# Making queries and denominators between the second quarter's maximum pair and the first value products

## The chip, the cores and the metric

The kernel runs on one core of a Trainium2 chip. The core has five engines that run side by side and meet only at semaphores: TensorE (PE, matrix products, with its weight loads shown as PEld), VectorE (DVE), ScalarE (ACT), GpSimd (POOL), and SyncE (SP), which here only issues DMA transfers. The metric is the device time of one execution in microseconds; the median of three runs is compared.

## The reference

Two transformer layers over 2048 tokens of width 128. The first holds a chunked linear memory with 16 heads of 8 dimensions and a mixture of 8 experts of which each token takes 2. The second holds the attention that this change is about (16 query heads of 64 dimensions, one shared key and value head), and a feed-forward of width 512.

```python
q = (x @ Wq + bq).reshape(B, S, H, DK)      # H = 16 heads, DK = 64
k = x @ Wk + bk                             # one key head
v = x @ Wv + bv                             # one value head
scores = jnp.einsum('bshd,btd->bhst', q, k) / np.sqrt(DK)
w = jax.nn.softmax(scores, axis=-1)
out = jnp.einsum('bhst,btd->bshd', w, v).reshape(B, S, H * DV)
return out @ Wo + bo
```

The result is x + attention(layernorm(x)), and then the feed-forward on top. Since the maximum of a row of scores is subtracted before the exponential, a head needs the maximum of each of its query rows before its first exponential.

## The kernel before, in words

The attention takes the queries in 4 blocks ("turns") of 512 and each block through 16 heads: 64 heads in a row, numbered c, which take some 18 us each from about 470 to 1635 us of the span. Each engine has its own hand-written order of work, a function `head(turn, c)`; the engines are tied together by counting semaphores alone, so an instruction that waits holds up all that stands behind it on its engine.

PE's work for one head is interleaved for three heads at once.

- **Scores of head c**, 8 steps of 256 keys by 512 queries, two steps to a quarter: `scores` for the even step of a quarter (it ends with a product of `minus_max` and ones, L1406) and `scores_high` and `scores_low` for the odd one. Products are of 16-bit halves: `khl`, `klh` for keys, `qhh`, `qlow` for queries (L1384). For an odd step ACT first writes the negative row maxima into the PSUM banks (`place_max`, L683), and `scores_high` waits for that; the even step needs `minus_max` itself.
- **Maxima of the next heads**: `max_pair(c+1, i)` for i = 4 to 7 and `max_pair(c+2, i)` for i = 0 to 3, two coarse products each (L1430), all into the same two PSUM banks. DVE reduces each pair (`pair_max`, L1036), and the next pair waits for that (`mx_free`). After pair 7 of a head DVE takes the row maximum (L1044). SP then writes it to DRAM and, when that has landed, reads it back spread over 128 partitions as `minus_max` (L355, L357), and ACT places it for that head's step 1.
- **Values**: `weigh_values(c, g)`, four quarters of probabilities by values (L1443), the last quarter of head c within head c + 1. Since one PSUM bank holds the sum, `weigh_values(c, 0)` waits until DVE has taken the sum of head c - 1 out (`osum`, L1057), after ACT has copied the other half (`save_output`, L689).
- **Queries** of heads c + 2 and c + 3, made in each even head c (`make_queries`, L1477, into PSUM bank SM). ACT copies them to 16 bits (`save_query`, L664, twice), DVE takes what is lost in the rounding (`low_query`, L1049, twice, between its reductions of pairs 6 and 7), and SP copies each to the other 64 partitions (`double_query`, `double_low`).
- **Denominators** of head c - 1 (`denominators`, L1450, also into bank SM): one sum over the partitions of POOL's running sums of probabilities (`acc`, L529), which DVE adds up (L1066).

In an even head the order on PE is, for the parts that matter here: step 0, step 1, pair 4, **queries**, last value quarter of the head before, pair 5, steps 2 and 3, pair 6, first value quarter, pair 7, steps 4 and 5, pair 0 of head c + 2 and so on, to **denominators** and pair 3 at the end. In an odd head the order is the same without queries.

Of the kernel before, what the change touches and what calls it, by code (L numbers as in the profile page):

```python
# [14 lines left out]
NB = 4  # L15
BT = T // NB
TPB = NT // NB
HEADS = 16
# [20 lines left out]
GROUP = 8  # L39
# [22 lines left out]
def build(nc, io, out):  # L62
    with ExitStack() as ctx:
# [186 lines left out]
        def closing(turn):  # L250

            return isinstance(turn, int) and turn == NB - 1
# [320 lines left out]
        def _(act):  # L573
# [87 lines left out]
            def save_query(turn, c):  # L661

                act.wait_ge(q_psum, turn * (HEADS // 2) + c // 2 + 1)
                nc.scalar.activation(qhh[0:DK, c % RING, :], ps[head_rows(c), SM, :], ACT.Identity,  # L664
                                     bias=bq[:, c % HEADS:c % HEADS + 1]).then_inc(qh_ready, 1)

            def exp_step(turn, c, j):
                act.wait_ge(st_ready, turn * (HEADS * STEPS) + c * STEPS + j + 1)
                if c > 0:

                    act.wait_ge(pv_done, turn * (HEADS * QUADS) + (c - 1) * QUADS + j // 2 + 1)
                    act.wait_ge(pool_acc, turn * (HEADS * ADDS) + (c - 1) * ADDS + max(1, j))
                nc.scalar.activation(pr[:, j, :, :], ps[:, 2 * (j % 2):2 * (j % 2) + 2, :],  # L673
                                     ACT.Exp).then_inc(p_ready, 1)

            def place_max(turn, c, j):


                if j == 1:
                    act.wait_ge(minus_in[c % 2], turn * (8 * HEADS) + 16 * (c // 2 + 1))  # L680
                if j > 1 or c > 0:
                    act.wait_ge(p_ready, turn * (HEADS * STEPS) + c * STEPS + j - 1)
                nc.scalar.activation(ps[:, 2:4, :], minus_max[:, c % 2, :].unsqueeze(1).broadcast_to([P, 2, BT]),  # L683
                                     ACT.Copy, scale=MSPLIT).then_inc(placed, 1)
# [19 lines left out]
            def head(turn, c):  # L704
                after = follow(turn, c)
                group = turn * 2 + c // GROUP - 1
                exp_step(turn, c, 0)
                exp_step(turn, c, 1)
                place_max(turn, c, 3)
                if c % 2 == 0 and after > 1:  # L710
                    save_query(turn, c + 2)
                    save_query(turn, c + 3)
                if c > 0:
                    save_output(turn, c - 1)
                exp_step(turn, c, 2)
                exp_step(turn, c, 3)
                place_max(turn, c, 5)
                exp_step(turn, c, 4)
                exp_step(turn, c, 5)
                place_max(turn, c, 7)  # L720
                if closing(turn) and 1 <= c % GROUP < NB:
                    normalise(c % GROUP - 1)
                if closing(turn) and 2 <= c % GROUP <= NB:
                    copy_xnT(4, c % GROUP - 2, SM)
                if c >= GROUP and c % GROUP == 6:
                    save_outT(group)
                exp_step(turn, c, 6)
                exp_step(turn, c, 7)
                if after:
                    place_max(turn, c + 1, 1)  # L730
# [35 lines left out]
        def _(dve):  # L766
# [315 lines left out]
            def head(turn, c):  # L1082
                after = follow(turn, c)
                i = c % GROUP
                earlier_group = turn * 2 + c // GROUP - 1
                parity = (c // GROUP - 1) % 2
                if after:
                    pair_max(turn, c + 1, 4)
                    pair_max(turn, c + 1, 5)
                if c > 0:  # L1090
                    add_output(turn, c - 1)
                if after:
                    pair_max(turn, c + 1, 6)
                if c % 2 == 0 and after > 1:
                    low_query(turn, c + 2)
                    low_query(turn, c + 3)
                if after:
                    pair_max(turn, c + 1, 7)
                    row_max(turn, c + 1)
                if after > 1:  # L1100
                    pair_max(turn, c + 2, 0)
                if c >= GROUP and i == GROUP - 1:
                    add_group(earlier_group, parity, turn + (c // GROUP - 1) // 2)
                if after > 1:
                    pair_max(turn, c + 2, 1)
                if closing(turn) and i < NB - 1:
                    dve.wait_ge(wo_added, ALL // GROUP - 2 + FREE["wo_added"])
                    tile_stats(i)
                if after > 1:
                    pair_max(turn, c + 2, 2)  # L1110
                if c > 0:
                    add_denominators(turn, c - 1)
                if after > 1:
                    pair_max(turn, c + 2, 3)
                if c >= GROUP and i == 0:
                    invert(earlier_group)
                if closing(turn) and i < NB - 1:
                    gather_stats(4, i)
# [45 lines left out]
        def _(pe):  # L1164
# [315 lines left out]
            def head(turn, c):  # L1480
                after = follow(turn, c)
                i = c % GROUP
                group, parity = turn * 2 + c // GROUP - 1, (c // GROUP - 1) % 2
                makes = c % 2 == 0 and after > 1

                scores(turn, c, 0)
                scores_high(turn, c, 1)
                scores_low(turn, c, 1)
                if after:
                    max_pair(turn, c + 1, 4)  # L1490
                if makes:
                    if c > 1:
                        pe.wait_ge(den_added, turn * HEADS + c - 1)
                    make_queries(c + 2, turn + (c + 2) // HEADS)
                if c > 0:
                    weigh_values(turn, c - 1, QUADS - 1)
                if after:
                    max_pair(turn, c + 1, 5)

                scores(turn, c, 2)  # L1500
                scores_high(turn, c, 3)
                scores_low(turn, c, 3)
                if after:
                    max_pair(turn, c + 1, 6)
                weigh_values(turn, c, 0)
                if after:
                    max_pair(turn, c + 1, 7)

                scores(turn, c, 4)
                scores_high(turn, c, 5)  # L1510
                scores_low(turn, c, 5)
                if after > 1:
                    max_pair(turn, c + 2, 0)
                if c >= GROUP and i >= 2 + PAIRS:
                    if makes:
                        pe.wait_ge(ql_ready, turn * HEADS + c + 4)
                    pe.wait_ge(den_added, turn * HEADS + c - 1)
                    if i == 2 + PAIRS:
                        project_group(group, parity)
                    else:  # L1520
                        turn_group(group)
                if closing(turn) and 2 <= i <= NB:
                    if makes:
                        pe.wait_ge(ql_ready, turn * HEADS + c + 4)
                    pe.wait_ge(den_added, turn * HEADS + c - 1)
                    transpose_xn(4, i - 2, SM)
                weigh_values(turn, c, 1)
                if after > 1:
                    max_pair(turn, c + 2, 1)

                scores(turn, c, 6)
                scores_high(turn, c, 7)
                scores_low(turn, c, 7)
                if after > 1:
                    max_pair(turn, c + 2, 2)
                weigh_values(turn, c, 2)
                if makes:
                    pe.wait_ge(ql_ready, turn * HEADS + c + 4)
                elif c > 1:
                    pe.wait_ge(den_added, turn * HEADS + c - 1)  # L1540
                elif c == 1:
                    pe.wait_ge(ql_ready, 4)
                if closing(turn) and 2 <= i <= NB:
                    pe.wait_ge(xnT_ready, 3 * NB + i - 1)
                if c >= GROUP and i == 2 + PAIRS:
                    pe.wait_ge(ot_ready, group + 1)
                if c >= GROUP and i == GROUP - 1:
                    pe.wait_ge(wo_added, group + 1 + FREE["wo_added"])
                if c > 0:
                    denominators(turn, c - 1)  # L1550
                if after > 1:
                    max_pair(turn, c + 2, 3)
# [121 lines left out]
```

## Time and profile before

| | |
|---|---|
| median of 3 runs | 1674.71 us (1672.4 to 1678.31) |
| profiled execution | 1678.39 us, of which 1676.7 us is the span |
| PE busy | 1562.2 us, 93% of the span |
| POOL busy | 1277.7 us, 76% |
| DVE busy | 1062.4 us, 63% |
| ACT busy | 950.4 us, 57% |

Busy shares are read stage by stage, since the first 470 us are another kind of work. An idle time in brackets at the end of a row is the time in which the engine stood still before that instruction, with the line that ended the wait. The matmuls of a group overlap, so what one group takes is read from the start of it to the start of the next.

### The profile page before, as it was taken

To read this page: it belongs to the slowest core of one execution; us is meant where nothing else is said; L and a number is where in the kernel's file an instruction comes from. 1 tells how busy PE (TensorE), PEld (TensorE's weight loads), DVE (VectorE), ACT (ScalarE), POOL (GpSimd) and SP (SyncE) were. 2 spreads that over 40 slices of the span, in tenths; PEclk is the share of its full clock that TensorE was granted. 3 is DMA by queue.
4 is the path that set the end of the run, shared out by engine and by line. 5 is a ranking of instruction groups with operands and counts; after the bars stand their busy time and mean duration, and the time that the engine had idled before them with its cause. 6 is when DMAs were issued, how large, how long until landed. Compare 5 with 4: busy or idle time off the path is not lost.

```text
span 1676.7 us, 30316 instructions
## 1 busy us (share of the span) xinstructions
PE 1562.2 (93%) x11936; PEld 720.0 (43%) x11936; DVE 1062.4 (63%) x1582; ACT 950.4 (57%) x1149; POOL 1277.7 (76%) x668
## 2 busy tenths in 40 slices
PE   3899997999799999999999999999999999999998
PEld 2798875666333333333333333333333333333336
DVE  6996555656666666666656666666666566677622
ACT  4000103222377777767767776776767667677762
POOL 4895232121289999998999998999899989989991
PEclk8999998999599999999999999999999999999999
DMA  2101110000101111112101111211111111112100
GB/s 77 42 20 30 39 47 1 29 19 10 23 17 17 16 39 17 15 16 42 17 14 34 20 15 16 43 17 14 28 24 17 13 42 17 17 14 38 14 7 26
DMA packets 61073, 40.31 MB, mean 24 GB/s; under 512 B 28720, under 2 KB 56080, under 8 KB 60944
## 3 DMA queue, kind: packets, MB, share of 16 engines
q1 hardware_dynamic: 60512, 38.30, 13.1%
q8 instruction: 91, 1.49, 0.4%
q14 instruction: 38, 0.31, 0.1%
q10 hardware_dynamic: 432, 0.21, 0.0%
HBM read 25.19 MB, written 4.37 MB: 18 GB/s over the span
## 4 chain that ended last, share of the span: by engine, by line
PE 62%; DVE 22%; DMA 11%; ACT 3%; issue 3%; POOL 0%; SPq 0%; DVEq 0%; ACTq 0%
PE ps L1443 20%; DVE cmax L1036 11%; PE ps L1384 9%; PE ps L1430 6%; DMA minus_max<-maxima 5%; DMA maxima<-m 5%; PE ps L1306 3%; DVE osum L1057 3%; PE ps L1256 2%; DVE qlow L1049 2%; PE ps L1198 2%; PE ps L1477 2%; PE ps L1463 2%; PE ps L1450 2%; ACT ps L683 1%
## 5 line engine op out<-in xcount | busy, mean ns | idle before, releaser
L529 POOL TENSOR_TENSOR acc<-acc,pr 128x1024 f32<-128x1024 f32 x382 | 899.4, 2355 | 81.7 <-ACT pr L673 36.1
L1036 DVE TENSOR_REDUCE cmax<-ps 128x1 f32<-128x1024 f32 x512 | 626.4, 1224 | 336.2 <-PE ps L1430 331.7
L673 ACT ACTIVATE pr<-ps 128x1024 f32<-128x1024 f32 x512 | 497.6, 1021 | 222.1 <-PE ps L1406 213.1
L1443 PE MATMUL ps<-pr,vt 128*64 128x512 f32 x2048 | 496.4, 604 | 25.5 <-DVE osum L1057 25.5
L683 ACT ACTIVATE ps<-minus_max 128x1024 f32<-128x1024 f16 x256 | 263.2, 1028 | 96.5 <-DMA minus_max<-maxima 89.7
L1384 PE MATMUL ps<-qhh,khl 64*128 64x512 f16 x1024 | 306.6, 377 | 8.1 <-ACT ps L683 7.2
L1384 PE MATMUL ps<-qhh,klh 64*128 64x512 f16 x1024 | 302.3, 377 | 0.0
L1443 PEld LDWEIGHTS ps<-pr,vt 128*64 128x64 f32 x2048 | 129.7, 136 | 252.7 <-issue 182.3
L1430 PE MATMUL ps<-khh,qhh 64*128 64x512 f16 x1024 | 206.9, 399 | 18.6 <-DVE cmax L1036 18.6
L1384 PE MATMUL ps<-qlow,klh 64*128 64x512 f16 x512 | 193.0, 377 | 0.0
L1384 PE MATMUL ps<-qlow,khl 64*128 64x512 f16 x512 | 193.0, 377 | 0.0
L1430 PEld LDWEIGHTS ps<-khh,qhh 64*128 64x128 f16 x1024 | 59.9, 110 | 267.5 <-DVE cmax L1036 175.9
L529 POOL TENSOR_TENSOR acc<-pr 128x1024 f32<-128x1024 f32 x64 | 150.6, 2353 | 10.2 <-ACT pr L673 10.1
L1384 PEld LDWEIGHTS ps<-qhh,khl 64*128 64x128 f16 x1024 | 97.7, 99 | 55.5 <-ACT ps L683 27.1
L1384 PEld LDWEIGHTS ps<-qhh,klh 64*128 64x128 f16 x1024 | 97.6, 99 | 54.3 <-issue 0.6
L1406 PE MATMUL ps<-minus_max,ones 64*128 64x512 f16 x512 | 97.7, 377 | 3.6 <-DMA minus_max<-maxima 3.6
L630 ACT ACTIVATE act<-ps 128x512 f32<-128x512 f32 x64 | 38.1, 596 | 104.5 <-PE ps L1315 99.6
L481 POOL TENSOR_TENSOR ew<-ew,wscale 128x512 f32<-128x512 f32 x8 | 8.3, 1039 | 93.3 <-DMA ew<-in_ew 93.3
L473 POOL TENSOR_TENSOR amat<-amat,eye 128x256 f32<-128x256 f32 x32 | 23.2, 724 | 68.9 <-DVE amat L898 68.9
L1384 PEld LDWEIGHTS ps<-qlow,khl 64*128 64x128 f16 x512 | 48.2, 94 | 60.3 <-issue 0.6
L456 POOL TENSOR_TENSOR qprod<-ukk,qdots 128x1024 f32<-128x1024 f32 (+7 forms) x44 | 63.1, 1461 | 14.0 <-DVE qdots L872 14.0
L1306 PE MATMUL ps<-ew,hidT 128*128 128x128 f32 x512 | 66.0, 284 | 6.2 <-DVE hidT L938 4.3
(182 smaller groups left out, 1875.2 us busy)
## 6 DMA issues: line engine op xcount, KB each, us to landing
minus_max<-maxima SPq DMA_DIRECT2D x64, 128.0 KB, 4.0
share<-inverses SPq DMA_DIRECT2D x14, 512.0 KB, 6.0
qhh<-qhh SPq DMA_DIRECT2D x64, 64.0 KB, 1.9
qlow<-qlow SPq DMA_DIRECT2D x64, 64.0 KB, 1.9
scratch<-ukk SPq DMA_DIRECT2D x32, 96.0 KB, 2.0
sub<-scratch SPq DMA_DIRECT2D x64, 48.0 KB, 1.9
ew<-in_ew SPq DMA_DIRECT2D x24, 128.0 KB, 2.1
x<-in_x SPq DMA_DIRECT2D x4, 256.0 KB, 6.3
```

The source lines that it names most:

```text
L456: last = nc.gpsimd.tensor_tensor(qprod[:, n % QSLOTS, 0:s1 - s0, a, :].rearrange("p s (h d) -> p s h d", d=DH), ukk[:, s0:s1, a, :].rearra ...
L529: nc.gpsimd.tensor_tensor(acc[:, c % 2, :, :], first, pr[:, j, :, :], ALU.add).then_inc(pool_acc, 1)
L630: nc.scalar.activation(act1[:, n % 2, :], bank(2 * (n % 2)), ACT.Silu, scale=1.0 / WSCALE).then_inc(act1_ready, 1)
L673: nc.scalar.activation(pr[:, j, :, :], ps[:, 2 * (j % 2):2 * (j % 2) + 2, :], ACT.Exp).then_inc(p_ready, 1)
L683: nc.scalar.activation(ps[:, 2:4, :], minus_max[:, c % 2, :].unsqueeze(1).broadcast_to([P, 2, BT]), ACT.Copy, scale=MSPLIT).then_inc(place ...
L1036: V.tensor_reduce(cmax[:, c % 2, i // 2, i % 2:i % 2 + 1], ps[:, at:at + 2, :].rearrange("p b c -> p (b c)"), AX.X, ALU.max).then_inc(mx_f ...
L1057: V.tensor_tensor(own, ps[DK:2 * DK, OB, :], own, ALU.add).then_inc(o_added, 1)
L1306: last = mm(ps[:, dst, t * P:(t + 1) * P], hidT[:, b % 2, j, t * P:(t + 1) * P], ew2[:, s, j, :], start=(j == 0), stop=(j == HID // P - 1))
L1384: done = mm(bank(at + a), keys[a][half, cols], queries[half, c % RING, :], start=first, stop=last, skip_group_check=placed)
L1406: last = mm(bank(a), ones16[half, :], minus_max[half, c % 2, :], start=False, stop=True)
L1430: last = mm(bank(at + a), qhh[half, c % RING, :].rearrange("d (p t) -> d t p", t=TPB)[:, i // 2, :], khh[half, m * BT:(m + 1) * BT], start ...
L1443: last = mm(ps[DK * a:DK * (a + 1), OB, :], vt[:, t, :], pr[:, t // 2, a, :], start=(t < 2), stop=(t >= KT - 2))
```

## The change

In an even head, the queries move on PE from behind pair 4 to behind pair 6, ahead of the first value quarter. With them ACT's two copies of the queries (`save_query`) move from ahead of `save_output`, behind the placement for step 3, to behind the placement for step 5. In an odd head, the denominators of the head before move on PE from the end of the head to behind pair 6, again ahead of the first value quarter, and DVE's addition of them (`add_denominators`) moves from ahead of pair 3's reduction to ahead of pair 7's. Even heads keep their denominators at the end. Waits go along with the work they guard. No instruction of arithmetic is added or taken away.

```diff
@@ ScalarE, head @@
                 place_max(turn, c, 3)
-                if c % 2 == 0 and after > 1:
-                    save_query(turn, c + 2)
-                    save_query(turn, c + 3)
                 if c > 0:
                     save_output(turn, c - 1)
                 exp_step(turn, c, 2)
                 exp_step(turn, c, 3)
                 place_max(turn, c, 5)
+                if c % 2 == 0 and after > 1:
+                    save_query(turn, c + 2)
+                    save_query(turn, c + 3)
@@ VectorE, head @@
                     pair_max(turn, c + 1, 6)
+                if c % 2 == 1:
+                    add_denominators(turn, c - 1)
                 if c % 2 == 0 and after > 1:
                     low_query(turn, c + 2)
                     low_query(turn, c + 3)
...
-                if c > 0:
+                if c > 0 and c % 2 == 0:
                     add_denominators(turn, c - 1)
@@ TensorE, head @@
                     max_pair(turn, c + 1, 4)
-                if makes:
-                    if c > 1:
-                        pe.wait_ge(den_added, turn * HEADS + c - 1)
-                    make_queries(c + 2, turn + (c + 2) // HEADS)
                 if c > 0:
                     weigh_values(turn, c - 1, QUADS - 1)
...
                     max_pair(turn, c + 1, 6)
+                if makes:
+                    if c >= GROUP and i == 0:
+                        pe.wait_ge(wo_added, group + FREE["wo_added"])
+                    if closing(turn) and i == NB:
+                        pe.wait_ge(xnT_ready, 3 * NB + i - 2)
+                    if c > 1:
+                        pe.wait_ge(den_added, turn * HEADS + c - 1)
+                    make_queries(c + 2, turn + (c + 2) // HEADS)
+                if c % 2 == 1:
+                    if c == 1:
+                        pe.wait_ge(ql_ready, 4)
+                    else:
+                        pe.wait_ge(den_added, turn * HEADS + c - 1)
+                    denominators(turn, c - 1)
                 weigh_values(turn, c, 0)
...
-                if c > 0:
+                if c > 0 and c % 2 == 0:
+                    if makes:
+                        pe.wait_ge(ql_ready, turn * HEADS + c + 4)
...
                     denominators(turn, c - 1)
```

On PE in an even head of the second turn, before, around the queries (`xnT,wq`); `khh,qhh` is a pair of maxima, `pr,vt` a value quarter:

```order
L1384 MATMUL ps<-qlow,klh 128x512
L1430 MATMUL ps<-khh,qhh 128x512 x2
L1477 MATMUL ps<-xnT,wq 128x512
L1443 MATMUL ps<-pr,vt 64x512 x4
L1430 MATMUL ps<-khh,qhh 128x512 x2
```

The same head in the changed kernel, whose PE lines are numbered two higher, at the place where the queries stand now, one pair and one quarter of scores later:

```order
L1386 MATMUL ps<-qlow,klh 128x512
L1432 MATMUL ps<-khh,qhh 128x512 x2
L1479 MATMUL ps<-xnT,wq 128x512
L1445 MATMUL ps<-pr,vt 64x512 x4
L1432 MATMUL ps<-khh,qhh 128x512 x2
```

The value quarter behind the queries was the last one of the head before; now it is the first one of the head itself.

On ACT in an even head, before, from the placement for step 3 to the one for step 7 (`qhh` are the copies of queries, `osum` is `save_output`, `pr` are exponentials):

```order
L683 ACTIVATE ps<-minus_max 128x1024
L664 ACTIVATE qhh<-ps,bq 64x512 x2
L689 ACTIVATE osum<-ps 64x512
L673 ACTIVATE pr<-ps 128x1024 x2
L683 ACTIVATE ps<-minus_max 128x1024
L673 ACTIVATE pr<-ps 128x1024 x2
L683 ACTIVATE ps<-minus_max 128x1024
```

And in the changed kernel:

```order
L683 ACTIVATE ps<-minus_max 128x1024
L689 ACTIVATE osum<-ps 64x512
L673 ACTIVATE pr<-ps 128x1024 x2
L683 ACTIVATE ps<-minus_max 128x1024
L664 ACTIVATE qhh<-ps,bq 64x512 x2
L673 ACTIVATE pr<-ps 128x1024 x2
L683 ACTIVATE ps<-minus_max 128x1024
```

The two copies now come after the second quarter's two exponentials and the placement for step 5. DVE's order in even heads is unchanged: pair 6, the two low passes, pair 7.

On PE at the end of an odd head, before (`acc,onehot` are the denominators):

```order
L1384 MATMUL ps<-qlow,klh 128x512
L1430 MATMUL ps<-khh,qhh 128x512 x2
L1443 MATMUL ps<-pr,vt 64x512 x4
L1450 MATMUL ps<-acc,onehot 32x128 x8
L1430 MATMUL ps<-khh,qhh 128x512 x2
```

And in the middle of an odd head of the changed kernel:

```order
L1386 MATMUL ps<-qlow,klh 128x512
L1432 MATMUL ps<-khh,qhh 128x512 x2
L1452 MATMUL ps<-acc,onehot 32x128 x8
L1445 MATMUL ps<-pr,vt 64x512 x4
L1432 MATMUL ps<-khh,qhh 128x512 x2
```

They stood behind the third value quarter, ahead of pair 3 of head c + 2; they stand now ahead of the first value quarter, and so ahead of pair 7 of head c + 1.

## Rows read from the trace of the kernel before

**Rows 1.** The page: the span, and the chain that ended last by engine.
```profile
span 1676.7 us, 30316 instructions
PE 62%; DVE 22%; DMA 11%; ACT 3%; issue 3%; POOL 0%; SPq 0%; DVEq 0%; ACTq 0%
```

**Rows 2.** Waits, 480 to 1620 us: waiter, releaser, us in total, times, longest.
```profile
PE ps L1443 <- DVE osum L1057: 25.3, 62, 0.4
ACT ps L683 <- DMA minus_max<-maxima: 83.7, 55, 4.1
PEld ps L1384 <- ACT ps L683: 26.2, 46, 1.0
```

**Rows 3.** Timeline of PE, an even head: start, us, engine, line, idle before.
```profile
931.08 0.39 PE L1384 MATMUL ps<-qhh,khl 64*128 64x512 f16 x1 [0.64 <-ACT ps L683]
...
931.74 0.38 PE L1430 MATMUL ps<-khh,qhh 64*128 64x512 f16 x2
932.05 1.13 PE L1477 MATMUL ps<-xnT,wq 128*128 128x512 f32 x2
933.10 1.94 PE L1443 MATMUL ps<-pr,vt 128*64 128x512 f32 x8
934.97 0.41 PE L1430 MATMUL ps<-khh,qhh 64*128 64x512 f16 x2
...
936.73 0.38 PE L1430 MATMUL ps<-khh,qhh 64*128 64x512 f16 x2
937.52 1.94 PE L1443 MATMUL ps<-pr,vt 128*64 128x512 f32 x8 [0.41 <-DVE osum L1057]
...
941.59 0.41 PE L1430 MATMUL ps<-khh,qhh 64*128 64x512 f16 x2 [0.28 <-DVE cmax L1036]
```

**Rows 4.** Critical chain around that head: start, us, what.
```profile
922.52 3.96 DMA maxima<-m
...
926.50 3.47 DMA minus_max<-maxima
...
940.22 1.24 DVE cmax L1036
```

**Rows 5.** Timeline of ACT, the same even head.
```profile
933.00 1.03 ACT L683 ACTIVATE ps<-minus_max 128x1024 f32<-128x1024 f16 x1
933.96 1.38 ACT L664 ACTIVATE qhh<-ps,bq 64x512 f16<-64x512 f32 x2
...
936.28 1.94 ACT L673 ACTIVATE pr<-ps 128x1024 f32<-128x1024 f32 x2 [0.33 <-PE ps L1406]
938.25 1.03 ACT L683 ACTIVATE ps<-minus_max 128x1024 f32<-128x1024 f16 x1
```

**Rows 6.** Timeline of DVE, the same even head.
```profile
938.66 1.53 DVE L1049 SCALAR_TENSOR_TENSOR qlow<-ps,bq,qhh 64x512 f16<-64x512 f32 x2
```

**Rows 7.** Timeline of PE, the end of an odd head.
```profile
911.70 0.64 PE L1450 MATMUL ps<-acc,onehot 128*32 128x128 f32 x16
912.28 0.41 PE L1430 MATMUL ps<-khh,qhh 64*128 64x512 f16 x2
```

**Rows 8.** Timeline of ACT and PE, the latest head with time to spare.
```profile
1559.30 1.03 ACT L683 ACTIVATE ps<-minus_max 128x1024 f32<-128x1024 f16 x1 [0.46 <-DMA minus_max<-maxima]
1560.91 0.38 PE L1384 MATMUL ps<-qhh,khl 64*128 64x512 f16 x1
```

**Rows 9.** Timeline of POOL and PE, the middle of an odd head.
```profile
989.90 2.35 POOL L529 TENSOR_TENSOR acc<-pr 128x1024 f32<-128x1024 f32 x1
989.99 0.38 PE L1430 MATMUL ps<-khh,qhh 64*128 64x512 f16 x2
```

**Rows 10.** The page's DMA issues: median us from issue to landing.
```profile
qhh<-qhh SPq DMA_DIRECT2D x64, 64.0 KB, 1.9
```

**Rows 11.** Timeline of PE, and a stretch's busy times, PEclk, DMA share, GB/s.
```profile
1374.44 0.39 PE L1406 MATMUL ps<-minus_max,ones 64*128 64x512 f16 x2 [1.83 <-DMA minus_max<-maxima]
1375.00:1380.00 5.00, 4.50 (x14) 1.30 (x16) 1.23 (x1) 4.62 (x6) 3.17 (x2) 0.66 0.00 0
```

More of the change, by code:

```diff
@@ L1516, in head @@
                         pe.wait_ge(ql_ready, turn * HEADS + c + 4)
-                    pe.wait_ge(den_added, turn * HEADS + c - 1)
+                    pe.wait_ge(den_added, turn * HEADS + c - 1 + c % 2)
                     if i == 2 + PAIRS:
@@ L1524, in head @@
                         pe.wait_ge(ql_ready, turn * HEADS + c + 4)
-                    pe.wait_ge(den_added, turn * HEADS + c - 1)
+                    pe.wait_ge(den_added, turn * HEADS + c - 1 + c % 2)
                     transpose_xn(4, i - 2, SM)
@@ L1536, in head @@
                 weigh_values(turn, c, 2)
[L1537 to L1548, printed above, removed]
-                if c > 0:
+                if c > 0 and c % 2 == 0:
+                    if makes:
+                        pe.wait_ge(ql_ready, turn * HEADS + c + 4)
+                    if closing(turn) and 2 <= i <= NB:
+                        pe.wait_ge(xnT_ready, 3 * NB + i - 1)
+                    if c >= GROUP and i == 2 + PAIRS:
+                        pe.wait_ge(ot_ready, group + 1)
                     denominators(turn, c - 1)
```

## The prediction

> **What bounds the kernel now.** I read the page's chain first: 62% of the span runs through PE, but 22% through DVE and 11% through DMA [rows 1]. An engine that is 93% busy and yet leaves a third of the chain to others is one side of a loop. The waits of the attention name the partners. PE stands still before the first value quarter of every head until DVE has taken out `osum`: 62 times, 25.3 us [rows 2]. That is the gap the change fills. ACT waits for `minus_max` from DMA before the placement for step 1 in 55 of the heads, and PE's weight loader then waits for a placement 46 times [rows 2].
>
> The timelines of one even head and the odd one before it put these together. When pair 7 has been reduced, the row maximum goes out to DRAM (3.96 us in this head) and comes back (3.47 us) [rows 4], ACT places it (1.03 us [rows 5]), and only then may PE start step 1 of the next head. At 931.08 it had stood still 0.64 us for that [rows 3]. So each head is a ring: step 1, pair 7, its reduction, two transfers, placement, step 1 of the next. What PE does between its pair 7 and the next step 1 lies beside the transfers. The question for each edit is therefore on which side of pair 7 it stands.
>
> **Even heads, part by part.** Without the queries behind pair 4, everything from there is earlier by 933.10 - 932.05 = 1.05 us [rows 3]: pair 5 at 933.92, pair 6 at 935.68. From a pair to the fp32 work behind it passes 932.05 - 931.74 = 0.31, so the queries start at 935.99 and the first value quarter at 937.04, against 937.52: PE gains 0.48, since the wait for `osum` is covered (before, 0.79 passed from pair 6 to the quarter, of which 0.31 would have sufficed).
>
> But pair 7 also needs DVE, and DVE does the two low passes first, which need ACT's copies. ACT's second-quarter exponentials follow pair 5 by 936.28 - 934.97 = 1.31, and the placement for step 5 follows it by 938.25 - 934.97 = 3.28 [rows 3, 5]: it starts at 937.20. The next instruction follows a placement by 933.96 - 933.00 = 0.96, and two copies take 1.38 [rows 5]. The copies are done at 938.85 and 939.54. DVE is ready for its low passes at 938.66 - 1.05 = 937.61 and now stands still 1.2 us until 938.85; both take 1.53 [rows 6], so pair 7 is reduced from about 940.42 (with a few hundredths for the semaphore and the next instruction), against 940.22 before [rows 4]. **The even head's ring gets 0.2 us longer, not shorter.** Behind the waiting low passes stands pair 7's reduction, for which the transfers wait, and also PE: pair 0 of head c + 2 would be due at 941.59 - 0.28 - 0.48 = 940.83 [rows 3], but its banks are free only 0.2 us later than before, at 941.79. PE gives back 0.96 us there, all it had gained and 0.2 more, so the figure holds whether the head is bound by PE or by the transfers.
>
> 31 even heads make queries: 31 x 0.2 = +6.2 us. Bounds: if the copies came early enough, DVE would be bound by PE's pair 7, and a head would gain at most the two waits, 0.48 + 0.28 = 0.76, -24 us in all. If the low passes started only when both copies are done (939.54), pair 7 would be 0.9 late, +28 us. I take the step-by-step value, which rests on durations of the same head.
>
> The moved copies also delay SP's doubling of the queries. Issued at 938.85, the first lands 1.9 us later [rows 10], at 940.75; pair 0 needs it at 940.83. That is tight, but pair 0 waits for its banks until 941.79 anyway. The low halves go out as long ahead of the maxima's transfer as before, so I cost the queue at nothing.
>
> **Odd heads, part by part.** The denominators take 912.28 - 911.70 = 0.58 us from start to start [rows 7]. Behind pair 6 they make 0.31 + 0.58 = 0.89 before the first value quarter instead of 0.79: pair 7 and the transfers start 0.10 later. DVE's addition fits into its wait for pair 7. What goes from the end, 0.58 us, is after pair 7, beside the transfers. An odd head bound by the transfers thus loses 0.10; one bound by PE gains 0.48. I read 62 - 46 = 16 heads, some half of them odd, in which the placement kept nothing waiting [rows 2]. The largest reserve is 1560.91 - 1559.30 - 1.03 = 0.58 [rows 8]; taking half of it for each (an estimate), the sum is 31 x 0.10 - 8 x 0.3 = +0.7 us. Bounds: all bound by PE, 31 x -0.48 = -15 us; the whole 0.58 added ahead of pair 7, +18 us.
>
> The denominators now need POOL's running sums some 10 us earlier. At the tightest place that I found, POOL turned to the next head at 989.90, and denominators behind the pair at 989.99 would have started at 990.30 [rows 9]. In the changed kernel the even heads' second-quarter exponentials, for which POOL waits, come about 1 us earlier, so I expect no wait; as an allowance for places where POOL is later I put 0.3 us in all.
>
> **Sum.** 6.2 + 0.7 + 0.3 = 7.2, less 0.5 for the last head, which is odd and has no transfers behind it: +6.7 us. Against the profiled execution of 1678.4 us (1.7 us of it outside the span), that is 1685.1. This execution was 3.7 us above the median of 1674.7, so the median should become 1681.4 us, 0.4% more.
>
> **The rivals.**
>
> *The gaps are simply filled.* 62 x 0.48 = -30 us, 1645, decided by whether pair 7's reduction follows PE. For it: the gap is in every head. Against it: the low passes stand between. The Trainium skill (Perfetto Trace Analysis, Optimization Strategies) would keep the matmul engine as highly used as possible and work on whatever it waits for; by that alone this is the result. The trace agrees that PE waits there, but not that the time is free. Chance 0.04.
>
> *The odd heads count in full.* If the transfers land early enough, by 0.6 us or more, the odd heads gain 0.48 while the even ones lose 0.2: 31 x -0.28 = -9, 1666. For it: the 16 heads that did not wait. Against it: the 55 waits of ACT for DMA. Chance 0.10.
>
> *No net change.* If each odd head gains 0.2 on average, the two halves cancel: 1674.7. Between the last case and the forecast. Chance 0.14.
>
> *The clock falls.* In heads with slow transfers PE stands still longer by 0.58. After PE had waited 1.83 us for `minus_max` and again for the placement, its granted clock averaged 0.66 in the next 5 us, a stretch of 1.2 GHz in a run otherwise at 2.4, at a cost of 5 x 0.34 = 1.7 us [rows 11]. If six more heads fall so, +10 us on top of the forecast: 1692. Against it: after the stop of 0.64 us at 931.08 the queries went at full speed, 1.05 us from start to start [rows 3]. The Trainium skill (TensorE: Matmul & The Clock Gate, HAM oscillation) tells of a kernel whose bursts were parted by waits for transfers and which went back to the low clock after each; the one dip here agrees with that. Chance 0.18.
>
> **How the numbers follow.** The forecast has 0.54, with a range of its own of 1676 to 1688. About 0.3% (5 us) is what a measurement of this kernel can tell from no change. Slower by more than that, above 1679.7: two thirds of the forecast and all of the clock, 0.36 + 0.18 + 0.01 = 0.55. Faster by more: the first two rivals and a little of the third, 0.13. The same: 0.32. For 8 in 10, the range leaves out the first rival and the ends of the second and the last: 1664 to 1692 us.
>
> **What would show it.** Right: DVE waits before L1049 for ACT's copies, some 1.2 us in 31 heads (about 37 us; before, none); PE's waits for `osum` before L1443 are nearly gone; PE's waits for `cmax` at pair 0 grow to about 1 us in even heads; in odd heads the stop before step 1 grows by some 0.5 us; busy times stay. Wrong in the even heads: low passes that start without a wait, or a pair 7 that is reduced earlier after step 1 than 940.22 - 931.08 = 9.14 us. Wrong in the odd ones: no longer stop at step 1 although the end of the head is shorter. Waits of the denominators for `acc` would show POOL as a bound that I costed too low.

## The result and the profile after

The changed kernel is slightly slower: the ratio to the kernel before is 1.0034 [1.0025, 1.0043], with medians of 1677.35 and 1671.09 us over 42 runs of each. The forecast was +0.4% and 1681.4 us. Of the 4 us between 1681.4 and 1677.35, 3.6 are the kernel before itself: three runs had put its median at 1674.71, and 42 put it at 1671.09. The step itself was forecast at +6.7 us and came out at +5.7 (4.2 to 7.2 by the interval).

The two profiled executions stand the other way round (1672.61 us after, 1678.39 before), each several us from its own median. So I compare waits and steps, not the two spans. The page of the changed kernel, its span and chain:

```profile
span 1670.9 us, 30323 instructions
PE 60%; DVE 13%; DMA 11%; ACT 6%; POOL 5%; issue 5%; SPq 0%; POOLq 0%; DVEq 0%; ACTq 0%
```

Against [rows 1], DVE gives up part of the chain to ACT, POOL and issue, while DMA keeps its 11%. The waits from 480 to 1620 us say what happened (waiter, releaser, us in total, times, longest):

```profile
ACT ps L683 <- DMA minus_max<-maxima: 74.6, 55, 3.0
DVE qlow L1049 <- ACT qhh L664: 38.7, 30, 1.3
PEld ps L1386 <- ACT ps L683: 34.2, 52, 1.0
PE ps L1432 <- DVE cmax L1036: 28.9, 30, 1.0
PE ps L1386 <- ACT ps L683: 13.3, 25, 0.7
PEld ps L1432 <- DMA qhh<-qhh: 10.0, 7, 1.4
PE ps L1452 <- POOL acc L529: 1.3, 1, 1.3
PE ps L1445 <- DVE osum L1057: 0.4, 1, 0.4
```

In the kernel before, the two rows of PE that grew were:

```profile
PE ps L1430 <- DVE cmax L1036: 9.5, 32, 0.8
PE ps L1384 <- ACT ps L683: 6.5, 15, 0.7
```

The wait for `osum` of [rows 2], 25.3 us in 62 heads, is gone but for one. Two others took its place: 28.9 us instead of 9.5 for `cmax` at pair 0, and more stops before step 1, for PE (13.3 us instead of 6.5) and for its weight loader. DVE has a wait that it did not have, before the low passes. The gap was moved, not closed.

The even head that answers to [rows 3], on PE (start, us, engine, line, and in brackets the idle time before):

```profile
930.41 0.39 PE L1386 MATMUL ps<-qhh,khl 64*128 64x512 f16 x1 [0.67 <-ACT ps L683]
...
935.00 0.38 PE L1432 MATMUL ps<-khh,qhh 64*128 64x512 f16 x2
935.32 1.12 PE L1479 MATMUL ps<-xnT,wq 128*128 128x512 f32 x2
936.37 1.94 PE L1445 MATMUL ps<-pr,vt 128*64 128x512 f32 x8
938.24 0.41 PE L1432 MATMUL ps<-khh,qhh 64*128 64x512 f16 x2
...
941.12 0.41 PE L1432 MATMUL ps<-khh,qhh 64*128 64x512 f16 x2 [0.96 <-DVE cmax L1036]
```

And DVE and ACT in the same head, which answer to [rows 4 to 6]:

```profile
938.19 1.53 DVE L1049 SCALAR_TENSOR_TENSOR qlow<-ps,bq,qhh 64x512 f16<-64x512 f32 x2 [1.29 <-ACT qhh L664]
939.75 1.23 DVE L1036 TENSOR_REDUCE cmax<-ps 128x1 f32<-128x1024 f32 x1
```

```profile
936.53 1.03 ACT L683 ACTIVATE ps<-minus_max 128x1024 f32<-128x1024 f16 x1
937.49 1.38 ACT L664 ACTIVATE qhh<-ps,bq 64x512 f16<-64x512 f32 x2
```

PE comes to pair 7 at 938.24, which is 7.83 us after step 1 (930.41). The ring doesn't go by that: the copies start at 937.49, behind the placement, DVE stands still 1.29 us for them, and pair 7 is reduced from 939.75, 9.34 us after step 1. Before, it was 9.14.

### The profile page after: what moved, and what is told of

It is laid out like the page before. It is cut to its first block, busy times and chain, and to the rows that moved or that the text cites. A ratio compares the mean times of both kernels' runs of the same rounds, so it can differ in the third digit from the quotient of the medians.

```text
span 1670.9 us, 30323 instructions
## 1 busy us (share of the span) xinstructions
PE 1552.8 (93%) x11936; PEld 710.5 (43%) x11936; DVE 1058.6 (63%) x1582; ACT 950.2 (57%) x1149; POOL 1278.2 (76%) x668
## 4 chain that ended last, share of the span: by engine, by line
PE 60%; DVE 13%; DMA 11%; ACT 6%; POOL 5%; issue 5%; SPq 0%; POOLq 0%; DVEq 0%; ACTq 0%
PE ps L1445 18%; PE ps L1386 11%; DMA minus_max<-maxima 6%; PE ps L1432 6%; POOL acc L529 5%; DVE cmax L1036 5%; DMA maxima<-m 4%; PE ps L1308 3%; DVE qlow L1049 3%; PE ps L1258 2%; PE ps L1200 2%; PE ps L1452 2%; ACT pr L673 2%; PE ps L1408 2%; ACT ps L683 2%
## 5 line engine op out<-in xcount | busy, mean ns | idle before, releaser
L1445 PEld LDWEIGHTS ps<-pr,vt 128*64 128x64 f32 x2048 | 124.3, 136 | 231.4 <-issue 195.0
L1049 DVE SCALAR_TENSOR_TENSOR qlow<-ps,bq,qhh 64x512 f16<-64x512 f32 x64 | 47.9, 748 | 40.8 <-ACT qhh L664 39.7
```

Source lines behind the costliest of these rows:

```text
L1049: V.scalar_tensor_tensor(qlow[0:DK, c % RING, :], ps[head_rows(c), SM, :], bq[:, c % HEADS:c % HEADS + 1], qhh[0:DK, c % RING, :], ALU.add ...
L1445: last = mm(ps[DK * a:DK * (a + 1), OB, :], vt[:, t, :], pr[:, t // 2, a, :], start=(t < 2), stop=(t >= KT - 2))
```

## The experiments

The runs come from three chips, on which the kernel before takes 1670.52 us (beside e1 to e4), 1684.46 us (beside e5 and e6) and 1682.68 us (beside e9 to e12). So ratios are compared, and times only within one chip.

The following table adds up PE's own stops in the attention, from the view of waits of each kernel's profiled execution (from 480 us to near the attention's end, at 1610 to 1650). "Time" is what the ratio makes of a kernel of 1671 us.

| kernel | `osum` | `cmax` | placement | `minus_max` | `acc` | sum | against before | time |
|---|---|---|---|---|---|---|---|---|
| before | 25.3 | 9.5 | 6.5 | 3.6 | 0 | 44.9 | | |
| the change | 0.4 | 28.9 | 13.3 | 3.0 | 1.3 | 46.9 | +2.0 | +5.7 |
| e1_even_half | 12.6 | 28.9 | 7.2 | 1.6 | 0 | 50.3 | +5.4 | +7.5 |
| e2_odd_half | 12.7 | 9.0 | 14.2 | 7.0 | 2.0 | 44.9 | 0.0 | -0.3 |
| e3_copies_first | 0.4 | 2.0 | 15.0 | 2.7 | 4.9 | 25.0 | -19.9 | -18.5 |
| e4_even_copies_first | 12.9 | 1.8 | 6.2 | 1.0 | 0 | 21.9 | -23.0 | -19.4 |
| e6_copies_moved_alone | 25.3 | 47.4 | 15.5 | 0.7 | 0 | 88.9 | +44.0 | +37.4 |

The sums are single executions, so a few us between the last two columns mean nothing; and e6 ran on another chip than the trace of before that it is set against. How much that can be, e11 shows, the change once more on the third chip: its stops sum up to 59.2 us instead of 46.9, with 24.2 at the placement. The pattern does mean something: what is taken from one column turns up in another, except where the copies come early.

### The two halves apart

`e1_even_half` takes the even heads' part of the change alone, `e2_odd_half` the odd heads' part alone.

```diff
 e1: even heads
-    save_query x2 behind place_max(turn, c, 3)
+    save_query x2 behind place_max(turn, c, 5)
-    make_queries behind max_pair(turn, c + 1, 4)
+    make_queries behind max_pair(turn, c + 1, 6)
 e2: odd heads
-    denominators ahead of max_pair(turn, c + 2, 3)
+    denominators behind max_pair(turn, c + 1, 6)
```

> The even heads of the change alone: queries behind pair 6, ACT's two copies behind the placement for step 5; the denominators of odd heads stand at the end of the head as before. Theory A (the loss is the low passes, which wait for the copies and hold up pair 7): 31 even heads x +0.2 us = +6 us, ratio about 1.0037, DVE waiting about 1.3 us before L1049 in 31 heads, PE about 0.96 us at pair 0. Rival B (the loss comes from the denominators ahead of pair 7 in odd heads): ratio 1.000 or below, since only the gap for osum is filled here (31 x -0.4 = -12 us at best, 0.993). Rival C (the later doubling of the queries is what costs): also slower, but with PE waits for the doubled queries at pair 0 instead of for the reduction.

> The odd heads of the change alone: denominators behind pair 6 on PE, their addition ahead of pair 7's reduction on DVE; the queries and their copies stand as before. Theory A: 31 x +0.1 us less what heads bound by PE get back, +0.7 us, ratio 1.0004 (0.999 to 1.002); the stop of PE before step 1 behind odd heads grows by about 0.5 us, as the 0.58 us taken from the end of the head was hidden beside the transfers. Rival B: the whole loss is here, ratio 1.0034. Rival D (the odd heads are bound by PE and gain): 31 x -0.48 = -15 us, ratio 0.991.

Measured: 1.0045 [1.0029, 1.006] for the even half, 0.9998 [0.9983, 1.0013] for the odd one, with medians of 1678.76 and 1672.02 us against 1670.52. The even half alone shows the wait of the low passes, word for word as the whole change does:

```profile
DVE qlow L1049 <- ACT qhh L664: 38.7, 30, 1.3
PE ps L1430 <- DVE cmax L1036: 28.9, 30, 1.0
PE ps L1443 <- DVE osum L1057: 12.6, 31, 0.4
```

The odd half has no such wait. It loses half of the wait for `osum` and gets it back at the placement (6.5 us before, 14.2 now) and at `minus_max`:

```profile
PE ps L1386 <- ACT ps L683: 14.2, 31, 0.7
PE ps L1445 <- DVE osum L1057: 12.7, 31, 0.4
PE ps L1432 <- DVE cmax L1036: 9.0, 31, 0.5
PE ps L1408 <- DMA minus_max<-maxima: 7.0, 6, 2.3
```

So the loss is the even heads', and the odd heads change nothing that can be measured.

### Where the copies stand on ACT

If the even head's ring is held by DVE, which waits for the copies, then copies ahead of the placement for step 5 must turn the loss into a gain. `e3_copies_first` does that in the changed kernel, `e4_even_copies_first` in the even half alone. `e6_copies_moved_alone` takes the opposite step: the kernel before with nothing moved but the copies.

```diff
 e3, e4
                 exp_step(turn, c, 3)
+                if c % 2 == 0 and after > 1:
+                    save_query(turn, c + 2)
+                    save_query(turn, c + 3)
                 place_max(turn, c, 5)
-                if c % 2 == 0 and after > 1:
-                    save_query(turn, c + 2)
-                    save_query(turn, c + 3)
```

> The whole change, but ACT makes its two copies of the queries ahead of the placement for step 5 instead of behind it (0.96 us earlier). Theory A: the copies then start 3.28 us after pair 5, the low passes at about 4.0 instead of 4.97, pair 7's reduction at about 5.55 instead of 6.5 after pair 5, and the even head's ring is 0.76 us shorter than before: 31 x -0.76 = -23 us, of which POOL, which takes 18.35 us per head in a third of the heads, may keep some: ratio 0.986 to 0.991 against before. Rivals B and C: the place of the copies matters little, ratio 1.00 to 1.0034; by C it helps by about the third of the heads in which PE's loader waits for the doubled queries, 7 x 1.4 us at most (0.998).

> The even half with ACT's copies ahead of the placement for step 5, the denominators of odd heads at the end as before. Theory A: as the run with the whole change and early copies, and 31 x 0.1 us better where the odd head is bound by the transfers, about 0.5 to 3 us: ratio 0.985 to 0.990. If the odd half helps once the even heads are shorter (rival D), this is slower than that run by up to 15 us.

> The kernel before, with only ACT's two copies of the queries moved behind the placement for step 5; PE's order and DVE's order are those of before. Theory A: the low passes start 4.97 us after pair 5 instead of 3.69, pair 7 is reduced 1.25 us later after step 1 of an even head, and nothing is gained on PE: 31 x 1.25 = +39 us, ratio 1.023. Rival: if the ring through pair 7 did not bind, PE's own wait at pair 0 would grow by the same 1.25, so both agree on the time; only where the copies are not what the low passes wait for is the ratio 1.00.

Measured: 0.9889 [0.9865, 0.9914] for e3, 0.9884 [0.9862, 0.9906] for e4, and 1.0224 [1.0205, 1.0242] for e6. With the copies one placement earlier on ACT, the same order on PE makes the kernel 18.5 us faster than before instead of 5.7 us slower (e3 against the change). In e4, the even head again, DVE and ACT:

```profile
925.30 1.53 DVE L1049 SCALAR_TENSOR_TENSOR qlow<-ps,bq,qhh 64x512 f16<-64x512 f32 x2 [0.29 <-ACT qhh L664]
926.86 1.23 DVE L1036 TENSOR_REDUCE cmax<-ps 128x1 f32<-128x1024 f32 x1
```

```profile
924.59 1.39 ACT L664 ACTIVATE qhh<-ps,bq 64x512 f16<-64x512 f32 x2
925.88 1.01 ACT L683 ACTIVATE ps<-minus_max 128x1024 f32<-128x1024 f16 x1
```

Step 1 of this head starts at 918.52 in the chain of e4:

```profile
918.52 0.82 PE ps L1384 x6
```

So pair 7 is reduced 926.86 - 918.52 = 8.34 us after step 1: 0.80 less than before, 1.00 less than in the change. Of the wait at the low passes 0.29 is left. 31 x 0.80 would be 25 us, and 19 came. Part of what is missing I put down to POOL, which in e4 has no stop in the last seven heads, from 1481 to 1605 us, as it has none before from 1510 to 1634; but no run takes that apart.

e6 shows that the copies' place alone does harm: ACT's copies late and PE's queries early leave DVE the same wait as in the change, with no time gained on PE against it.

```profile
DVE qlow L1049 <- ACT qhh L664: 38.7, 30, 1.3
PE ps L1430 <- DVE cmax L1036: 47.4, 31, 1.5
PE ps L1443 <- DVE osum L1057: 25.3, 62, 0.4
```

e4 is the best of the kernels whose output is the reference's; e3, which moves the odd heads' denominators too, is as fast within its interval. e4 leaves 12.9 us of the waits for `osum` standing and e3 0.4, so filling the odd heads' gaps brings nothing here either.

### What the end of an odd head is worth

The odd half takes 0.58 us from the end of a head. The forecast called nearly all of that hidden beside the transfers. `e5_filler_odd_end` and `e12_filler_again` put it back into the changed kernel as products of constants that nobody uses; `e11_change_again` runs the change itself beside e12.

```diff
                     max_pair(turn, c + 2, 2)
                 weigh_values(turn, c, 2)
...
+                if c % 2 == 1:
...
+                    for k in range(2):
+                        for r in range(P // QW):
+                            mm(ps[r * QW:(r + 1) * QW, SM, 0:P], onehot[:, c % GROUP, :], ident[:, :], ...)
```

The dots stand for the denominators of even heads and for waits on semaphores.

> The whole change, with products of constants of the denominators' shape and number (8 products, 0.58 us from start to start in the trace of before) put at the end of each odd head, where the denominators stood before; their result is read by nobody. Theory A (the end of an odd head lies beside the transfers of the next head's maxima, and the change left PE a stop of about 0.7 us there): the extra work costs next to nothing, 32 x 0.05 us = 2 us at most, 1.0034 to 1.005 against before, and PE's stops before step 1 shrink again. Rival D (odd heads are bound by PE): 32 x 0.58 = +18 us, ratio 1.014.

> The change itself once more, as the base for the next run on the same chip: 1.0034 against before (1.0025 to 1.0043). On a chip whose transfers are slower, somewhat more of the odd heads are bound by them and the ratio may rise to 1.005.

> The change with 0.58 us of products of constants at the end of each odd head, on the same chip as the change itself. Theory A: at most 2 us more than the change beside it, ratio of the two 1.000 to 1.001, up to 1.003 where the transfers of this chip are quick; rival D: 18 us more, 1.011.

Measured: 1.0065 [1.0042, 1.0088] for e5, 1.0048 [1.0031, 1.0064] for e11, 1.0085 [1.0067, 1.0103] for e12. On the same chip the filler costs 1696.68 - 1691.22 = 5.5 us of the 32 x 0.58 = 18.6 us that it adds, more than I had allowed. Roughly 13 us lie beside the transfers, a third of the time does not. The difference of the two ratios, 0.0037, is about one and a half times what the intervals together leave open (0.0025), so that third is an estimate. The stops of PE give the same size by another way. The placement's row in e11 and then in e12:

```profile
PE ps L1386 <- ACT ps L683: 24.2, 47, 0.7
```

```profile
PE ps L1386 <- ACT ps L683: 14.3, 37, 0.7
```

With the wait for `minus_max` (4.8 us in e11, 1.6 in e12) and the one for `acc` (0.8 and 0.4), 13.5 us of stops vanish under the filler, and 18.6 - 13.5 = 5.1 us are left to be paid.

### The odd heads without the write of the maxima

If the transfers are what swallows the odd heads' gain, then it must appear where they are short. e9 is the kernel before, and e10 the odd half, both without the write of the row maxima to DRAM after the first head; `minus_max` is read back at once, with the first head's values. The queries are scaled to a hundredth so that exponentials stay small. The outputs of these two are not the reference's. The same pair without the scaling (e7, e8) gave no time.

```diff
                 sp.wait_ge(rowmax_ready, turn * HEADS + c + 1)
-                sp.dma_start(maxima..., m16[:, :]).then_inc(max_out, 16)
-                sp.wait_ge(max_out, turn * (16 * HEADS) + 16 * (c + 1))
+                if turn * HEADS + c == 0:
+                    sp.dma_start(maxima..., m16[:, :]).then_inc(max_out, 16)
+                    sp.wait_ge(max_out, 16)
                 sp.dma_start(minus_max[:, c % 2, :], ...)
...
```

Left out here are the scaling and DVE's wait for the write, which goes with it.

> The kernel before, without the transfer that writes the row maxima to DRAM for heads after the first, and with the queries scaled to a hundredth, so that the exponentials stay near 1 with the maxima of head 0 that every head then reads: the output is not the reference's, all other work is done. The ring of each head is shorter by the write, about 2.8 us. Theory A: the heads are then bound by PE and DVE, some 0.4 us less per pair of heads and none of the slow writes: ratio 0.989 to 0.995 against before. It is the base for the next run.

> The odd half of the change with the same transfer left out and the same scaled queries. Theory A: with the transfers no longer the bound, the odd half gains what it promised, 0.48 us per odd head, 15 us less than the run before it (ratio of the two 0.991), unless POOL's sums come too late for the denominators, which may keep up to half of it (0.995). Rival (the move is worth nothing whatever bounds the head): the same time as the run before it.

Measured: 0.984 [0.9822, 0.9859] for e9 and 0.9818 [0.9801, 0.9836] for e10, 1655.16 and 1651.88 us against 1682.68. Both miss. e9 gains 27 us where I expected at most 18. e10 is only 3.3 us below e9, where 15 had been expected, or 7.5 with POOL in the way. The chains of the two pages, e9 and then e10:

```profile
PE 74%; DVE 21%; issue 3%; ACT 2%; POOL 1%; DMA 0%; SPq 0%; DVEq 0%; ACTq 0%; POOLq 0%
```

```profile
PE 56%; POOL 25%; DVE 13%; issue 4%; ACT 2%; DMA 0%; POOLq 0%; SPq 0%; DVEq 0%; ACTq 0%
```

In both, the transfers are off the chain. In e10 a quarter of it runs through POOL. PE's waits in e9:

```profile
PE ps L1444 <- DVE osum L1058: 24.8, 61, 0.4
PE ps L1431 <- DVE cmax L1037: 10.3, 32, 1.2
```

And in e10:

```profile
PE ps L1446 <- DVE osum L1058: 12.6, 31, 0.4
PE ps L1433 <- DVE cmax L1037: 10.7, 32, 1.1
PE ps L1453 <- POOL acc L530: 8.7, 8, 1.9
```

The odd half takes 24.8 - 12.6 = 12.2 us of PE's stops away. The denominators, which now need POOL's running sums earlier, wait 8.7 us for them. The difference, 3.5 us, is what was measured (3.3). POOL's own timeline in e10 shows why:

```profile
639.55 1.28 POOL L537 TENSOR_TENSOR osum<-share,osum 128x512 f32<-128x512 f32 x1
...
657.91 1.26 POOL L537 TENSOR_TENSOR osum<-share,osum 128x512 f32<-128x512 f32 x1
...
676.25 1.27 POOL L537 TENSOR_TENSOR osum<-share,osum 128x512 f32<-128x512 f32 x1
```

From one to the next are 18.36 and 18.34 us, without an idle time in between. A run of heads that hold such a normalisation cannot go on faster than that, whatever PE gains in them. POOL has the same pace in e9 (from 642.14 to 660.51 and 678.87), but there the denominators come at the end of the head and never wait for `acc`. Shown, then: with the transfers short the odd heads do have a gain of some 12 us on PE, and POOL takes most of it.

## Why the prediction was right, and where it was not

**The even head, the main term.** The wait of DVE before the low passes: 1.2 us in 31 heads, some 37 in all, was forecast; 1.29 at the head looked at, and 38.7 in 30 heads, came. Pair 7 reduced 9.34 us after step 1, forecast and measured. PE's wait at pair 0, 0.96 and 0.96. Of the price, 31 x 0.2 = 6.2 us, e1 makes 7.5 us (4.8 to 10.0 by its interval). That the low passes hold the ring isn't only argued: e4 differs from e1 by the place of the copies alone, and pair 7 is reduced 8.34 us after step 1.

**The odd head, the second term.** +0.7 us was forecast for 31 heads, and e2 gives -0.3 (-2.8 to +2.2). The size of the sum stands; its parts don't quite. The stops before a head's first scores did grow, nearly all of it behind odd heads: in e2 by 7.7 us at the placement and 3.4 at `minus_max`, which is 0.36 us for each of the 31 where 0.5 was forecast. So the part of the 0.58 us that is not hidden was mis-sized: I took 8 heads x 0.3 = 2.4 us, where the filler points to some 5.5. With that, the term would be 31 x 0.10 - 5.5 = -2.4 us, just inside e2's interval; the change against e1 makes -1.8. The reserve had been read from the placements that kept nothing waiting, and the heads in which the stop is shorter than 0.58 were left out of that count.

That the total came so close is in part luck: the even term was a little too small and the odd one too large. The 0.5 us for the last head no run takes apart.

**POOL.** I put 0.3 us for it, and one wait of 1.3 us came. As a cost of this change that is a small miss. As a bound it was under-read: it is the next one as soon as the transfers are short (e10), and `acc` also costs e3 4.9 us.

**The doubling of the queries.** It was called tight. The weight loader did wait for it in 7 heads, 10.0 us, up to 1.4. e1 has the same row, and in e3 and e4, which bring the doubling forward together with the copies, 0.4 us is left of it; so these two runs alone can't tell the low passes from the doubling as the cause. The trace of the change can. The head shown above is one of the 7:

```profile
941.09 0.15 PEld L1432 LDWEIGHTS ps<-khh,qhh 64*128 64x128 f16 x2 [1.43 <-DMA qhh<-qhh]
```

PE's stop at pair 0 is 0.96 there, and 0.96 or 0.97 in all 30 heads, with or without such a wait of the loader. So the doubling added nothing to the low passes' cost, as forecast.

**Busy times.** I wrote that they stay. PE's went from 1562.2 to 1552.8 us. In e11, the same kernel, it is 1562.0, so this need not come from the change.

**The rivals.** *The gaps are simply filled* (1645, a gain of 30 us) fails for the change. With the copies elsewhere on ACT the direction is right and the size is not: e3 gains 18.5 us, and e4 as much with half of the gaps left open, so even there it is the shorter ring that pays. The Trainium skill (Perfetto Trace Analysis, Optimization Strategy) says to find the gaps of the engine and then what they wait for, and to make that start sooner or finish faster. The runs bear out its second half: filling the gap alone brought +5.7 us, and filling it with the copies, for which pair 7's reduction waited, started sooner brought -18.5 (e3). *The odd heads count in full* (1666) falls with e2. *No net change* (1674.7) needed a gain of 0.2 per odd head, 6 us, which e2 excludes (at most 2.8). *The clock falls* (1692): the windows of the changed kernel give the granted clock as the third number from the end. One of the seven stretches of the attention, the one in which the dip of [rows 11] lies before:

```profile
1260.00:1400.00 140.00, 134.48 (x940) 46.01 (x942) 90.29 (x96) 100.94 (x110) 129.89 (x57) 1.00 0.15 23
```

It is 1.00 there (0.99 before) and in the other six stretches too. The dip that the rival builds on did not come once in this execution. The run before was also not "otherwise at 2.4", as the prediction says of it: that holds for the attention, while from 450 to 460 us its granted clock is 0.50.

## What to carry to other kernels

Where an engine waits in every round of a loop, find the loop that sets the period before filling the gap: follow one round from a start to its own next start, and ask of each instruction that is moved on which side of the slowest link it lands. The instruction that is moved on PE may be harmless and its consumer two engines on decide: here the same queries made the kernel slower or faster by where two copies stood on ACT. And when a bound is taken away, look for the engine whose own work nearly fills the period (POOL, 18.35 us a head), since it gives the gain back.

## What the runs showed of the hardware

Two things I had not expected.

The read of `minus_max`, 128 KB spread from a row of 1 KB in DRAM, takes as long as it does partly because of what stands before it. The DMA issues (KB each, median us to landing) of e11 and then of e9, on the same chip:

```profile
minus_max<-maxima SPq DMA_DIRECT2D x61, 128.0 KB, 4.1
maxima<-m SPq DMA_DIRECT2D x61, 1.0 KB, 3.0
```

```profile
minus_max<-maxima SPq DMA_DIRECT2D x62, 128.0 KB, 2.9
```

Without the write into the same row just ahead of it the same read lands after 2.9 us instead of 4.1; e10 has 2.9 too. So e9 took not 3.0 us out of the ring but some 4.2, which goes with its larger gain. Whether it is the write to the same place or the issue right behind it that costs, no run tells apart.

The other is the start of the attention. The stretch from 450 to 460 us, in the change and then in e1, which have the same work there:

```profile
450.00:460.00 10.00, 7.45 (x36) 2.40 (x36) 4.77 (x4) 5.13 (x5) 3.97 (x2) 0.50 0.04 9
```

```profile
450.00:460.00 10.00, 5.83 (x36) 2.06 (x36) 6.92 (x7) 4.44 (x5) 6.02 (x2) 0.69 0.19 26
```

The granted clock is 0.50, the lower level (1.2 GHz) throughout, in one execution, and 0.69, partly the higher one (2.4), in the other; in the 10 us before, it is 0.50 in both. That is a difference between executions which no step of the change explains; what it does to the first heads I did not take apart.
